# A five-stage transformer block on eight cores: constant products on TensorE in three stages, earlier router logits, and statistics moved to the stage ahead

**Trace summary.** The page is one execution under the profiler, slowest core; times in us unless marked ns, Lnnn a source line. Parts: engine busy times, 40 slices in busy tenths (PEclk is TensorE's granted clock), DMA queues, the critical chain, the costliest instruction groups (busy, mean ns, idle before and its releaser), DMA issues. The chain is left out here.

```text
span 640.0 us, 9976 instructions; the slowest of 8 cores (633.1 to 640.0 us)
## 1 busy us (share of the span) xinstructions
PE 552.5 (86%) x3520; PEld 456.5 (71%) x3520; DVE 460.7 (72%) x1122; ACT 372.9 (58%) x560; POOL 154.9 (24%) x146
## 2 busy tenths in 40 slices
PE   4399888999835997799999987999997977999996
PEld 3399867777525996567888856888875756788884
DVE  3859776777466586659999967676863565988885
ACT  2278525766622674567887735666554217777774
POOL 4696762100060362100000964101000110000000
PEclk9989987999965898899999999999998977999999
DMA  7322101101000000034524000101000001211111
GB/s 208 92 67 65 35 5 30 34 19 35 1 0 1 2 2 23 11 102 136 132 82 127 0 1 21 30 19 34 17 2 1 1 1 30 72 47 53 34 34 33
DMA packets 27943, 26.18 MB, mean 41 GB/s; under 512 B 4095, under 2 KB 21139, under 8 KB 27894
## 3 DMA queue, kind: packets, MB, share of 16 engines
q1 hardware_dynamic: 27894, 25.54, 14.8%
HBM read 21.27 MB, written 0.59 MB: 34 GB/s over the span
## 5 line engine op out<-in xcount | busy, mean ns | idle before, releaser
L669 DVE CUSTOM_DVE_ANT_0 ec_sums<-ec_ps_s,k_within 128x256 f32<-128x256 f32 x128 | 48.3, 421 | 21.0 <-PE ec_ps_s L850 20.1
L663 DVE TENSOR_REDUCE b_mx<-b_ps_s 128x2 f32<-128x512 f32 x64 | 43.2, 687 | 19.3 <-PE b_ps_s L850 19.3
L1033 ACT ACTIVATE ec_pT<-ec_ps_t 128x512 f32<-128x512 f32 x64 | 38.2, 598 | 31.5 <-PE ec_ps_t L872 30.5
L1033 ACT ACTIVATE b_pT<-b_ps_t 128x512 f32<-128x512 f32 x64 | 38.0, 596 | 21.5 <-PE b_ps_t L863 20.8
L431 ACT ACTIVATE f_h<-f_ps_h 128x1024 f32<-128x1024 f32 x36 | 36.7, 1025 | 18.8 <-PE f_ps_h L261 18.7
L431 ACT ACTIVATE d_h<-d_ps_h 128x1024 f32<-128x1024 f32 x36 | 36.7, 1026 | 14.9 <-PE d_ps_h L261 14.8
L441 ACT ACTIVATE f_hh<-f_h 128x1024 fp32r<-128x1024 f32 x36 | 38.0, 1061 | 6.7 <-DVE f_h L489 6.4
L441 ACT ACTIVATE d_hh<-d_h 128x1024 fp32r<-128x1024 f32 x36 | 37.3, 1057 | 7.3 <-DVE d_h L489 7.1
L863 PE MATMUL b_ps_t<-b_qm,b_kz 128*128 128x256 f32 x128 | 37.5, 327 | 2.9 <-DVE b_qm L677 2.2
L498 DVE TENSOR_TENSOR f_hl<-f_h,f_hh 128x1024 fp32r<-128x1024 f32 x32 | 38.7, 1222 | 0.1
L498 DVE TENSOR_TENSOR d_hl<-d_h,d_hh 128x1024 fp32r<-128x1024 f32 x32 | 37.9, 1221 | 0.3
(11 more groups left out here) (533 smaller groups left out, 1714.4 us busy)
## 6 DMA issues: line engine op xcount, KB each, us to landing
k_rawstack<-in_L_ffn_w SPq DMA_DIRECT2D x12, 256.0 KB, 3.6
k_rawstack<-in_L_ffn_routed_up SPq DMA_DIRECT2D x8, 256.0 KB, 2.9
k_rawstack<-in_L_ffn_routed_down SPq DMA_DIRECT2D x8, 256.0 KB, 3.9
d_gates_wide<-gate_rows SPq DMA_DIRECT2D x8, 256.0 KB, 5.3
d_xT<-gate_rows SPq DMA_DIRECT2D x8, 256.0 KB, 4.6
f_gates_wide<-gate_rows SPq DMA_DIRECT2D x8, 256.0 KB, 3.5
f_xT<-gate_rows SPq DMA_DIRECT2D x8, 256.0 KB, 3.5
b_kz<-b_ks SPq DMA_DIRECT2D x28, 64.0 KB, 2.0
```

Source lines behind the costliest of these rows:

```text
L663: ins = dve.tensor_reduce(mx[:, u, :], ps_s[:, head % 2, :, :], AX.X, ALU.max)
L669: ins = dve.tensor_tensor_reduce(sums[:, head % 2, c, :], ps_s[:, head % 2, c, :], dist["within"][:, c, :], 1.0, LOWEST, ALU.add, ALU.max, ...
L1033: act.activation(pT[:, head % (QUADS * HG), :, :], ps_t[:, head % 2, :, :], ACT.Exp, scale=SM_SCALE).then_inc(sem["probs"], 1)
```

**Starting point.**

| what | us |
|---|---|
| time, median of 3 runs | 643.57 (642.73 to 643.67) |
| the profiled execution's own time | 641.82 |
| its span, slowest core (core 2) | 640.0 |
| spans of the 8 cores | 633.1 to 640.0 |
| TensorE busy | 552.5 (86%) |
| VectorE busy | 460.7 (72%) |
| ScalarE busy | 372.9 (58%) |
| GpSimd busy | 154.9 (24%) |

**Computes.**

```python
x = L0_attn_x                                                     # (32, 256, 128) float32
x = x + 0.5 * _L0_ffn_ref(_layernorm(x), ...)                     # expert choice     stage a
x = x + _L0_attn_ref(_layernorm(x), L0_attn_W_qkv)                # attention         stage b
x = x + 0.5 * _L0_ffn_ref(_layernorm(x), ...)                     # expert choice     stage c
x = x + 0.5 * _L1_ffn_ref(_layernorm(x), ...)                     # token choice      stage d
x = x + _L1_attn_ref(_layernorm(x), ...)                          # attention + MLP   stages ec, em
x = x + 0.5 * _L1_ffn_ref(_layernorm(x), ...)                     # token choice      stage f

def _L0_ffn_ref(x, router_w, w1, b1, w2, b2):                     # 8 experts, capacity 65 of 256 tokens
    scores_t = swapaxes(softmax(x @ router_w.T), 1, 2)
    gate_vals, sel_idx = top_k(scores_t, capacity)                # each expert picks its tokens
    y = gelu(x[b_idx, sel_idx] @ w1 + b1) @ w2 + b2
    return zeros_like(x).at[b_idx, sel_idx].add(y * gate_vals[..., None])

def _L1_ffn_ref(x, ...):                                          # 1 shared and 8 routed experts
    probs = softmax(x @ router_w)
    top_k_prob, top_k_idx = top_k(probs, 2)                       # each token picks two experts
    gates = einsum('bsk,bske->bse', top_k_prob, one_hot(top_k_idx, 8))
    routed_out = sum(gates[..., e:e+1] * expert_e(x) for e in range(8))
    return shared(x) + routed_out + x
```

**Change tried.** In both token-choice stages ScalarE stores the plain transposed tokens (`xT`) of a unit ahead of their rounded copy (`xh`), and TensorE computes all logits (`route(0)`, `route(1)`) ahead of `up(0)`. For the last stage (f) the layer-norm statistics of its first unit are computed at the end of em, by VectorE between that stage's last `norm2(1)` and `sum2(3)`, and the power of -1/2 by GpSimd; f begins with `known=1`. Constant products are added: 4 at the end of the second attention, 2 at the start of em, and in the second expert-choice stage (c) 8 behind the sixth round of the choice and 10 behind the counts. TensorE takes its instructions in order, so the 8 stand ahead of the threshold's transposition.

```diff
 def token_choice(..., store=None, known=0):
         def _(pool):
-            for u in range(UNITS):
-                layernorm_rstd(pool, T, tmp, s_var, s_rstd, tiles(u), u)
+            for u in range(known, UNITS):
+                layernorm_rstd(pool, T, tmp, s_var, s_rstd, tiles(u), u - known)
...
             keep_warm(pe, T, ps_h[:, 0, :], 12)
             turn_x(0)
             keep_warm(pe, T, ps_h[:, 0, :], 2)
             turn_x(1)
+            route(0)
+            route(1)
             for m in range(NU + 1):
                 if m < NU:
-                    up(m, None if m else route)
+                    up(m)
...
             for u in range(UNITS):
                 act.wait_ge(s_tp, u + 1)
+                act.activation(xT[:, u, :], ps_g[:, u, :], ACT.Copy).then_inc(s_xT, 1)
                 act.activation(xh[:, u * UW:(u + 1) * UW], ps_g[:, u, :], ACT.Copy).then_inc(s_xh, 1)
-            for u in range(UNITS):
-                act.wait_ge(s_xl, u + 1)
-                act.activation(xT[:, u, :], ps_g[:, u, :], ACT.Copy).then_inc(s_xT, 1)
...
+            for u in range(known, UNITS):
+                layernorm_stats(dve, T, st, tmp, s_stats, s_var, tiles(u), u - known)
             for u in range(UNITS):
-                layernorm_stats(dve, T, st, tmp, s_stats, s_var, tiles(u), u)
-            for u in range(UNITS):
-                dve.wait_ge(s_rstd, u + 1)
+                if u >= known:
+                    dve.wait_ge(s_rstd, u - known + 1)
...
 def attention(...):
                     weigh_values(q)
+                    if kept and q == NQUADS - 1:
+                        keep_warm(pe, T, bank_s[0], 4)
...
 def project_and_mlp(...):
         def _(pool):
             for k in range(2):
                 for u in range(NU) if k else (LAST,):
+                    if k and u == LAST:
+                        layernorm_rstd(pool, T, tmp_next, s_vnext, s_rnext, slice(0, UT))
...
             turn(0)
             turn_result()
+            keep_warm(pe, T, ps_h[:, 0:2, :].rearrange("p c w -> p (c w)"), 2)
...
                 if u:
                     norm2(u - 1)
+                if u == UT // MT:
+                    layernorm_stats(dve, T, st_next, tmp_next, s_snext, s_vnext, slice(0, UT))
+            dve.wait_ge(s_rnext, 1)
...
 def expert_choice(...):
             turn_scores()
             if start:
                 pe.wait_ge(start["count_rounded"], 1)
+            if not start:
+                pe.wait_ge(s_round, ROUNDS - 2)
+                keep_warm(pe, T, ps_h[:, 3, :], 8)
             pe.wait_ge(s_round, ROUNDS + 1)
             pe.transpose(ps_thr, ...).then_inc(s_thr, 1)
             count()
+            if not start:
+                keep_warm(pe, T, ps_h[:, 3, :], 10)
...
-        token_choice(nc, "f", ..., store=(...))
+        token_choice(nc, "f", ..., store=(...), known=1)
```

More of the change, by code:

```diff
@@ L270, in load_stack, with token_choice @@
     sp.dma_start(raw[:, 1, :].rearrange("p (c d) -> p c d", c=FC), S["weights"][k][1]).then_inc(done, 16)
-def token_choice(nc, tag, T, router, S, gate_rows, first_time, pool_late=None, loads=(), store=None):
+def token_choice(nc, tag, T, router, S, gate_rows, first_time, pool_late=None, loads=(), store=None, known=0):
     x, mean, rstd, ident = T["x"], T["mean"], T["rstd"], T["ident"]
@@ L364, in route, with up @@
                 ins.then_inc(s_lg, 1)
-            def up(m, between=None):
+            def up(m):
                 e, i = divmod(m, UNITS)
@@ L380, in up @@
                     ins.then_inc(s_up[half], 1)
-                    if between:
-                        between(half)
             def turn_gates():
@@ L1148, in project_and_mlp @@
         s_var, s_pow = ([n.sem(f"{k}{i}") for i in range(2)] for k in ("var", "pow"))
+        st_next, tmp_next = n.sb("st_next", [P, TILES, 6]), n.sb("tmp_next", [P, 2, TILES])
+        s_snext, s_vnext, s_rnext = (n.sem(k) for k in ("stats_next", "var_next", "rstd_next"))
         block = ctx.enter_context(nc.Block())
@@ L1873, in program @@
             project_and_mlp(nc, "em", T, a_all, rows, bias["one"], mlp)
-        token_choice(nc, "f", T, router1, S, A["gate_rows"][1], False, store=(out.rearrange("b (c p) d -> p (b c) d", p=P), s_out))
+        token_choice(nc, "f", T, router1, S, A["gate_rows"][1], False, store=(out.rearrange("b (c p) d -> p (b c) d", p=P), s_out), known=1)
 def kernel(**inputs):
```

**Outcome.** Faster: a run takes 1.4% less time than it did.

The time falls to 634.0 us, from 643.2 us before: a ratio of 0.9858 with a 95% interval of 0.9829 to 0.9888, that is 9.1 us (7.2 to 11.0). The forecast was 635.1 us, with a range of 631.0 to 640.0.

A forecast was written before the change was run, and what follows sets the result against it. Where the change acts, the prediction took a chain of short steps as the limit, no engine, with TensorE at half clock behind its waits. 4.4 + 4.2 + 1.8 - 1.7 - 0.2 = 8.5 us faster: 635.1 us, range 631.0 to 640.0.

The forecast's parts named there:

- the order of the router's products: Stages d and f: both routes ahead of up(0) bring logits and gelu about 3 us sooner; 4.4 us in f, 4.2 in d, clock included.
- The clock's part: Both token-choice stages: up(1) then runs at 2.4 GHz and saves about 2.4 us more.
- The deduction for the gates' way through memory: Last stage f: the gates' way through memory gains somewhat less than the sum of 5.4 us, so 4.4 is counted.
- The step that failed: Stage c: a warm gather gains about 2.3 us, less about 0.6 for eight constant products still running; 1.8 us counted as gain.
- The delay: Stage c: the eight constant products still run when the last round ends, costing about 0.6 us.
- The gather's net gain: Stage c: the gather, at clock 0.52, would when warm follow VectorE's places; about 2.3 us gained.
- The moved statistics: em and f: 1.8 us added in em, while f's first transposition still waits for twelve constant products; loss 1.7 us.
- The constant products around em: Around em: they delay its chain by about 0.7 us and win about as much by the clock; 0.2 us lost.

**Why the prediction was right in its sum and wrong in stage c.**

**The main cause of the gain is the order of the router's products.** The prediction took 4.4 us for the last stage and 4.2 for the first token-choice stage, from two effects: logits 3 us sooner, and up(1), the second unit of 12 products, at 2.4 GHz, 2.4 us. With that order alone (and the plain copy on ScalarE that it needs early), and nothing else of the change, the kernel gained 8.8 us (4.2 to 13.3), against 9.1 (7.2 to 11.0) for the whole change; the two stages fell by 4.2 and 5.45 us, in the whole change by 5.4 and 5.75. In stage f, core 2, the logits were stored 3.36 us after the first transposition instead of 6.90, TensorE's wait for the gelu fell from 3.51 to 0.61 us, and up(1) took 2.9 us instead of 5.3.

**The clock's part was sized nearly rightly**, at 2.4 us a stage. With 14 constant products in the idle time and the router where it had been, the gelu came no sooner and up(1) took 2.9 us; the stages fell by 2.05 and 2.0 us. In the whole change the granted clock of that stretch is 1.00 of 2.4 GHz instead of 0.62, and TensorE no longer idles for 3.5 us ahead of it. The Trainium skill, page "TensorE: Matmul & The Clock Gate", section "What's actually happening", says that the array's clock is set by how busy the engine has been recently; the trace agrees, with 0.62 behind the idle 3.51 us and 1.00 behind an idle 0.61.

**The deduction for the gates' way through memory was not borne out.** The prediction took the sum of 5.4 us down to 4.4 in the last stage because it expected that way to gain less. There the turned gates were stored 5.6 us earlier after the first transposition (11.2 instead of 16.8, core 2), and from that store to VectorE's first product with the gates it took 6.3 us before and 6.2 in the whole change (medians over the 8 cores), so nothing had to be deducted. In the first token-choice stage the same way takes 7.6 and 7.8 us in median, but it differs by core, in both kernels: VectorE waited 1.7 to 4.3 us for the transfer before and 1.9 to 4.6 in the whole change. The waits of core 0 before, then of cores 0 and 4 of the whole change:

```profile
DVE d_h L489 <- DMA d_gates_wide<-gate_rows: 1.7, 1, 1.7
```

```profile
DVE d_h L487 <- DMA d_gates_wide<-gate_rows: 4.1, 1, 4.1
```

```profile
DVE d_h L487 <- DMA d_gates_wide<-gate_rows: 2.4, 1, 2.4
```

Core 0 took 119.9 us for that stage in both kernels, core 4 of the whole change 115.6. Where the waits were alike, the stage was 5.4 us shorter: 122.0 us at a wait of 3.4 before (core 1), 116.6 at 3.5 in the whole change (core 2). So its gain depends on how long that transfer takes on a core, and why that differs the runs don't show.

**The step that failed is stage c, the second expert-choice stage.** The prediction took 2.3 us of gain from a gather (the one-hot products that collect the chosen tokens) at full clock, less 0.6 for eight constant products still running when the last round of the choice ends: 1.8 us. The ten constant products behind the counts, and everything behind the gather, it put at nothing. In the profiled executions of the two kernels the stage became 2.65 us longer, and without its 18 constant products the kernel took no longer than with them (9.7 us gained against 9.1). Timeline of the stage in the whole change, core 2:

```profile
194.16 3.78 PE L113 MATMUL c_ps_h<-k_sel 128*128 128x512 f32 x8 [5.31 <-DVE c_m L1477]
...
196.56 0.42 DVE L1477 MAX8 c_m<-c_yT 32x8 f32<-32x256 f32 x1
...
197.87 0.31 PE L1622 MATMUL c_ps_o<-k_ident,c_m 32*128 32x32 f32 x1
...
199.86 3.77 PE L113 MATMUL c_ps_h<-k_sel 128*128 128x512 f32 x10
...
203.47 0.65 PE L1636 MATMUL c_ps_h<-c_at,c_xn_hi 128*128 128x260 f32 x4
...
210.43 5.16 PE L1692 MATMUL c_ps_yt<-c_tg,c_at 128*65 128x4 f32 x64
```

Over the profiled executions of two kernels with the 18 products (16 cores) and of four without them (26 cores), the means of the three parts are (the first up product is the first of the experts' matrix products, right behind the gather):

| part of stage c | without | with | difference |
|---|---|---|---|
| first statistics to threshold | 15.6 | 16.5 | +1.0 |
| threshold to first up product | 12.1 | 10.7 | -1.4 |
| first up product to the next stage | 46.3 | 47.0 | +0.7 |

Together they come to 0.3 us more, little beside the 70.3 to 76.1 us that single cores took. The delay was 1.0 instead of 0.6: on core 2 the last round ends at 196.98, and the threshold's transposition starts at 197.87 behind the eight, 0.9 us later; in the kernel before it followed within 0.1 us. The gather's net gain was 1.4 instead of 2.3: on this core the eight ran at a granted clock of 0.50 and the ten at 0.63, and the ten held the gather up to 203.47, while the first places, which take 1.24 us a sequence, were there by 202.5. On 6 of the 16 cores the ten took 2.5 us, and the second part 9.8 us: there the forecast 2.3 came in full. On the other 10 cores they took 3.8 to 4.6 us and the part 11.0 to 12.5. A core of the first kind, core 2 with the statistics put back in the last stage:

```profile
192.89 3.44 PE L113 MATMUL c_ps_h<-k_sel 128*128 128x512 f32 x8 [5.31 <-DVE c_m L1471]
...
197.57 2.54 PE L113 MATMUL c_ps_h<-k_sel 128*128 128x512 f32 x10
...
200.34 0.72 PE L1630 MATMUL c_ps_h<-c_at,c_xn_hi 128*128 128x260 f32 x4 [0.23 <-DVE c_at L1363]
```

Its ten ran at a granted clock of 1.00, and its gather waits for the places and not for the ten. The third part wasn't in the prediction. In the 12 us behind the first up product the granted clock of core 2 was 0.86 before and 0.72 in the whole change, and 1.00 on that core when the statistics were put back in stage f (windows of the three kernels, in this order):

```profile
207.30:219.30 12.00, 11.80 (x116) 11.57 (x117) 4.71 (x10) 6.67 (x14) 5.46 (x6) 0.86 0.01 1
```

```profile
208.90:220.90 12.00, 11.99 (x106) 12.00 (x107) 3.16 (x9) 5.41 (x10) 4.92 (x6) 0.72 0.00 1
```

```profile
206.00:218.00 12.00, 11.85 (x129) 11.65 (x130) 5.89 (x12) 7.97 (x16) 6.17 (x6) 1.00 0.00 1
```

The part took 46.3, 47.7 and 44.7 us. With the constant products, the three cores at 1.00 through these 12 us, which also had the short second part, took 70.3 to 70.5 us for stage c, and those at 0.72 needed 73.5 to 76.1. At 0.72 were 12 of the 16 cores with the constant products, and 7 of the 26 without. Why a core does or doesn't, when the program is the same, the runs leave open. With eight constant products more among the 64 narrow ones, the longest of these still took 250 ns on 6 of 8 cores, and the kernel gained 6.4 us (3.9 to 8.7) instead of 9.1 (7.2 to 11.0), which the intervals don't set apart.

**The moved statistics were judged rightly as a loss.** The prediction had them cost 1.7 us, as VectorE has no pause in front of the last sum of the MLP stage (em). With them em takes 28.75 us, without them 27.2, and the last stage gets 0.35 us back: a loss of 1.2. The Trainium skill, page "PSUM — Partial Sum Buffer", section "Engine vs sequencer instructions", says that VectorE's queue is strictly first in, first out; the trace agrees, with the statistics from 506.37 to 508.17 and the sum straight behind.

**The constant products around em**, four at the end of the attention and two at em's start, were forecast to lose 0.2 us; this step missed. With them, and the statistics back in the last stage, em took 27.2 us on every core, against 27.2 to 29.8 (median 28.45) before, and the attention ahead 0.35 us more (111.05): 0.9 us won in one execution of each kernel.

So the total, 8.5 us forecast and 9.1 measured, was near in part by luck, as terms missed in opposite directions. In the traces the two token-choice stages won 11.15 us instead of 8.6, the attention and em lost 0.75 instead of 1.9, and c lost 2.65 where 1.8 had been counted as won.

**What to carry to other kernels.**

On an engine that works in order, try the few small products that start the longest serial chain (here router, softmax, table load, gelu) ahead of the big ones. Here it paid twice, as TensorE had otherwise idled 3.51 us and run the next stretch at a granted clock of 0.62. Price constant products that are to raise a clock by what stands behind them in the same queue and by how long they take at the low clock (here 3.8 us for eight, at a granted clock of 0.5), and look at the next stretch too, not only at the one that they were meant for. Before moving work into the stage ahead, look whether that engine has a pause there and whether the stage that gives it up starts with it; here neither was so, and 1.55 us were paid for 0.35.

**What the runs showed of the hardware that had not been expected.**

TensorE's clock can fall while the profile calls the engine busy: in the 12 us of core 2 above it was busy for 11.99 us at a mean granted clock of 0.72, with the 64 products of 4 columns in them, whose longest took 251 ns there and 198 ns where the clock held. And one stage of one program took 70.3 to 75.7 us on the eight cores of a single execution (the whole change with the statistics back in f); the granted clock in those 12 us was 1.00 on the three fastest of them and 0.72 on the slowest.
